# One stream of attention slots over all batches, with queries and keys spread per head by DMA

## The chip, the cores and the metric

The kernel runs on one core of one Trainium2 chip. The metric is the device time of one execution in microseconds (us); lower is better. Of three timed runs the median is 1528.19 us (1526.72 to 1531.44).

## The reference, cut to what matters

```python
h = tok(x[..., 0], W0, W1, Wo)            # relu(x W0') * (x W1'), then Wo': 4 batches x 512 tokens x 256
h = concatenate([cls_tok, h], axis=1)     # one more token: T = 513
h = h + attn(layernorm(h))
h = h + moe(layernorm(h))                 # 64 experts, top 8, and a shared expert

def attn(x):                              # 16 heads of size 16, values of size 32
    q1, q2, k1, k2 = x @ Wq1, x @ Wq2, x @ Wk1, x @ Wk2
    a1 = softmax(causal(q1 k1' / 4)); a2 = softmax(causal(q2 k2' / 4))
    y = (a1 - lam * a2) @ v               # per head; then y normalised over its 32 values
    return (1 - LAMBDA_INIT) * y @ Wc
```

The mask keeps the keys at or before a query. The kernel keeps the class token last, so tokens 0 to 511 fill four blocks of 128 rows (NQ = 4) and the 513th token is the "tail": its queries are scored by themselves.

## The kernel before, in words

The first half of the program (lines up to 1060) does tokens and attention; the second half does routing and experts and begins once the first has drained. Only the first half is changed.

In the first half each engine runs a list of its own, written out by hand, and semaphores tie the lists together. Work is cut into **slots**: slot s of a batch is query block i = s mod 4 of head n = s div 4, so a batch has 64 slots (SLOTS) and the four batches 256. In a slot TensorE (PE) writes the scores of both attentions (`scores`, L996 and the causal mask L998) into one of two bank pairs; VectorE (DVE) takes row maxima (L765); ScalarE (ACT) takes exponentials (L521). The scores of slot s wait for the exponentials of slot s - 2. Later the two attentions are combined (DVE, L776, L_ATT = 4 slots later), turned (PE, L1008, L_TURN = 5), copied out (L760 or L507, one slot after that) and multiplied with the values (PE, L1023, L_PV = 7). DVE then takes the head's result out of the bank (`take_y`, L697), and PE's next head waits for that. Every four heads, `centre`, `spread` and `scale_y` normalise (DVE, with POOL).

Other work is **hosted**: `schedule` puts pieces of one bank each into free half-slots: the token layers of the next batch (x, gu, to, xh, qkt), its query and key projections (qk, L890), this batch's values (v, L905), the tail (tt, tv, ty) and the output projection of the batch before (yt, pc).

The projections hold 4 heads in 128 partitions, split into a high and a low float32r part (`qs`, `ks`). A head's scores want another layout: 128 rows made of both attentions, four high/low pairings and 16 dimensions. The pieces **rp** make it: per head, two matmuls by selection matrices `sel` for the queries and two for the keys (L916, 512 columns each), two copies on ACT (L474) and one on DVE (L643) into `q4` and `k4`, which have two buffers.

Each batch ends by itself: seven slots without scores of its own drain the lags, then the next batch starts. The tail's scores (L964, 32 matmuls) are made in that drain, through banks 0 and 1. For batch 0 they stand ahead of the first slot. Batches 1 and 2 are one loop body.

SyncE (SP) issues DMAs in program order: constants, weights, x, the stores of h for batch 0, then eight DMAs that fill the experts' pages `x_pages` (L331), and later loads of x and stores of h and o.

Of the kernel before, what the change touches and what calls it, by code (L numbers as in the profile page):

```python
# [27 lines left out]
def vit_layer(nc, x, cls_tok, W0, W1, Wo, Wq1, Wq2, Wk1, Wk2, Wv, Wc, lq1, lk1, lq2, lk2,  # L28
# [41 lines left out]
    ys = nc.dram_tensor("y_rows", [YR, D], F32, kind="Internal").ap()  # L70

# [11 lines left out]
    with ExitStack() as ctx:  # L83
# [3 lines left out]
        def sem(name):  # L87
# [8 lines left out]
        sel = sb("sel", [P, 2, 2, HG, P], F32R)  # L96
# [10 lines left out]
        lam_in = sb("lam_in", [P, 4, H, HS])  # L107
# [25 lines left out]
        q4 = sb("q4", [P, 2, 2, S], F32R)  # L133
        k4 = sb("k4", [P, 2, S], F32R)
        v = sb("v", [P, NR, H * VD])
# [34 lines left out]
            qk_ps hi_sb lo_sb qkt_ps qkt_hi qkt_lo qblk_sb v_ps v_sb rp_ps rpq_sb rpk_sb  # L170
# [5 lines left out]
         qk_ps, hi_sb, lo_sb, qkt_ps, qkt_hi, qkt_lo, qblk_sb, v_ps, v_sb, rp_ps, rpq_sb, rpk_sb,  # L176
# [3 lines left out]
         ) = (sem(n) for n in names)  # L180


        TP = 4
        YB = 6
        BG = 7
# [4 lines left out]
        L_ATT, L_TURN, L_PV = NQ, NQ + 1, NQ + 3  # L190
        last_slot = SLOTS - 1 + L_PV

        TAIL_SLOT = SLOTS + NQ - 1

        PACE = 0.9

        NORM_Y = 3
# [4 lines left out]
        w1_raw = flat[:, EC * D:2 * EC * D].rearrange("p (c d) -> p c d", c=EC)  # L202
        wo_raw = flat[:, 2 * EC * D:2 * EC * D + DC * DE].rearrange("p (c d) -> p c d", c=DC)
# [19 lines left out]
        def schedule(first, last):  # L223


            at = [[] for _ in range(2 * (last_slot + 1))]
            for n in range(1, H):
                at[2 * (NQ * n - 3) + 1].append(("rp", 2 * n, 0))
                at[2 * (NQ * n - 2)].append(("rp", 2 * n + 1, 0))
            free = [2 * sl + half for sl in range(TAIL_SLOT) for half in range(2)  # L230
                    if (sl % NQ, half) in ((0, 0), (0, 1), (1, 0), (2, 1)) and (sl < SLOTS or half == 1)]

            todo = [("v", i, 0, 4, 0) for i in range(NQ)]

            todo += [(kind, i, -1, {"yt": 1, "pc": 4}[kind], 2 * NORM_Y) for kind, i in projection_pieces]
            todo += [("v", NQ, 0, 4, 0), ("tt", 0, 0, 2, 0), ("tv", 0, 0, 10, 0), ("ty", 0, 0, 2, 0)]
            todo += [(kind, i, 1, {"x": 1, "gu": 4, "to": 4, "xh": 1, "qkt": 15}[kind], 0)
                     for kind, i in token_pieces()]

            todo += [("qk", j, 1, 4, 2 * (NQ * (HG * (j // 2 + 1) - 1) - 1)) for j in range(2 * NG)]  # L240
            total = sum(job[3] for job in todo)
            done = 0
            stats_from = 0
            for kind, i, t, share, first_half in todo:
                if kind == "xh":

                    first_half = stats_from + 2 * NQ
                pace = PACE * 2 * TAIL_SLOT * done / total
                k = min(f for f in free if f >= max(first_half, pace))
                free = [f for f in free if f > k]  # L250
                done += share
                if kind == "to":
                    stats_from = k
                if not (first and t < 0) and not (last and t > 0):
                    at[k].append((kind, i, t))
            if not last:
                at[2 * SLOTS].append(("rp", 0, 1))
                at[2 * SLOTS + 2].append(("rp", 1, 1))
            return at

        prologue = ([(k, i, 0) for k, i in token_pieces()] + [("qk", j, 0) for j in range(2 * NG)]
                    + [("rp", 0, 0), ("rp", 1, 0)])

        plan = schedule(False, False)
        slot_of = {piece: k // 2 for k, at_k in enumerate(plan) for piece in at_k}
        last_piece = [piece for at_k in plan for piece in at_k][-1]


        centre_slot = [0] + [NQ * HG * k + L_PV for k in range(1, NG)]
        centre_slot[0] = min(c for c in range(slot_of[("ty", 0, 0)] + 1, SLOTS)  # L270
                             if all(abs(c - other) >= NQ for other in centre_slot[1:]))

        turn_of = [sum(c < centre_slot[k] for c in centre_slot) for k in range(NG)] + [NG]
        norm_rows = [slot_of[("xh", i, 1)] - 1 for i in range(NR)]

        def bank_of(k):


            return {(0, 1): 1, (1, 1): 3}.get((k // 2 % NQ, k % 2), BG) if k < 2 * SLOTS else BG

# [8 lines left out]
        def left(kind, i, t):  # L289
            return {"x": (x_sb, t * DC + (i + 1)), "gu": (hid_sb, t * GU + (i + 1)), "to": (h_sb, t * NR + (i + 1)),  # L290
                    "xh": (xht_sb, t * NR + (i + 1)), "qk": (lo_sb, t * (2 * NG) + (i + 1)), "qkt": (qkt_lo, t + 1),
                    "v": (v_sb, t * NR + (i + 1)), "tt": (tt_sb, t + 1), "tv": (tm_sb, t + 1), "ty": (ty_sb, t + 1),
                    "rp": ((rpq_sb, rpk_sb)[i % 2], t * H + (i // 2 + 1)),
                    "yt": (yt_sb, t * NR + (i + 1)), "pc": (pc_sb, t * NR + (i + 1))}[kind]
# [7 lines left out]
        def _(sp):  # L302
# [16 lines left out]
            def store(b, ready, src, dst, done):  # L319
                for i in range(NR):  # L320

                    sp.wait_ge(ready, b * NR + (i + 1))
                    sp.dma_start(dst[bass.ds(b * T + P * i, rn[i]), :], src[0:rn[i], i, :]).then_inc(done, 16)


            sp.wait_ge(x_ps, DC)
            load_x(sp, 1)
            store(0, h_sb, h, h_dram, h_out)
# [4 lines left out]
            sp.wait_ge(x_ps, 2 * DC)  # L333
            load_x(sp, 2)
            store(1, h_sb, h, h_dram, h_out)
            with sp.Fori(1, B - 2) as b:
                sp.wait_ge(x_ps, b * DC + 2 * DC)
                load_x(sp, b + 2)
                store(b - 1, pc_sb, o, o_dram, o_out)
                store(b + 1, h_sb, h, h_dram, h_out)  # L340
            store(B - 3, pc_sb, o, o_dram, o_out)
            store(B - 1, h_sb, h, h_dram, h_out)
            store(B - 2, pc_sb, o, o_dram, o_out)
            store(B - 1, pc_sb, o, o_dram, o_out)
# [6 lines left out]
        def _(pool):  # L351
# [34 lines left out]
            def head_scale(b, k):  # L386

                m = 1 if k == 0 else P
                pool.wait_ge(yc_sb, b * NN + (turn_of[k] + 1))
                nc.gpsimd.tensor_tensor(ysq[0:m, :, :], y[0:m, :, :], y[0:m, :, :], ALU.mult).then_inc(ysq_sb, 1)  # L390
                pool.wait_ge(yvar_sb, b * NN + (turn_of[k] + 1))
                nc.gpsimd.tensor_tensor(yrs[0:m, :], ysum[0:m, 1, :], neg_half[0:m, :], ALU.pow).then_inc(yrs_sb, 1)

            def batch(b, first, last):

                if not first:
                    head_scale(b - 1, NG)
                todo = [(centre_slot[k], k) for k in range(NG)]
                if not last:
                    todo.append((slot_of[("to", NR - 1, 1)], None))  # L400
                for _, k in sorted(todo, key=lambda e: e[0]):
                    if k is None:
                        norm_scale(b + 1)
                    else:
                        head_scale(b, k)

            norm_scale(0)
            batch(0, True, False)
            with pool.Fori(1, B - 1) as b:
                batch(b, False, False)  # L410
            batch(B - 1, False, True)
            head_scale(B - 1, NG)

        @block.scalar
        def _(act):
# [9 lines left out]
            def piece(kind, i, t, bank):  # L425
# [12 lines left out]
                elif kind == "xh":  # L438
                    act.wait_ge(xht_ps, t * NR + (i + 1))

                    wait(act, v_ps, t * NR)
                    nc.scalar.copy(xt[:, :, P * i:P * i + rn[i]],
                                   src[:, 0:DC * rn[i]].rearrange("p (c n) -> p c n", c=DC)).then_inc(xht_sb, 1)
                elif kind == "qk":
# [3 lines left out]
                    wait(act, rp_ps, t * (2 * H) - 2 * H + 2 * HG * (g + 1))  # L448
# [11 lines left out]
                elif kind == "v":  # L460
# [3 lines left out]
                    wait(act, pv_ps, t * SLOTS)  # L464
                    wait(act, tv_ps, t)
                    nc.scalar.copy(v[0:m, i, :], src[0:m, :]).then_inc(v_sb, 1)
                elif kind == "rp" and i % 2 == 0:
                    n = i // 2
                    act.wait_ge(rp_ps, t * (2 * H) + (i + 1))

                    wait(act, s_ps, t * SLOTS + NQ * (n - 1))
                    for m in range(2):
                        rows = slice(4 * HS * m, 4 * HS * (m + 1))
                        q = nc.scalar.copy(q4[rows, n % 2, m, :], src[rows, :])  # L474
                    q.then_inc(rpq_sb, 1)
# [6 lines left out]
                elif kind == "pc":  # L482
                    act.wait_ge(pc_ps, t * NR + (i + 1))
                    nc.scalar.copy(o[0:rn[i], i, :], src[0:rn[i], 0:D]).then_inc(pc_sb, 1)

            def tail_exp(b):
# [3 lines left out]
                nc.scalar.activation(pt[:, :], ps[0:TC, 0:2, :].rearrange("p k n -> p (k n)")[:, 0:T], ACT.Exp,  # L490
# [7 lines left out]
            def batch(b, first, last):  # L498
                at = schedule(first, last)
                for s in range(last_slot + 1):  # L500
# [24 lines left out]
                    if s == TAIL_SLOT + 1 and not last:  # L525
                        tail_exp(b + 1)
# [1324 lines left out]
```

## Time and profile before

| | us |
|---|---|
| median of three runs | 1528.19 |
| the profiled execution's own time | 1542.45 |
| its span in the trace | 1540.5 |
| PE busy, share of the span | 1209.7, 79% |
| DVE busy | 921.9, 60% |
| ACT busy | 760.2, 49% |
| POOL busy | 422.8, 27% |

"Busy" is the time in which an engine has an instruction under way. Matmuls overlap and their ends are modelled, so the pace of matmuls is read from start to start. PEclk is the granted clock of TensorE: 1.00 is 2.4 GHz, 0.50 is 1.2 GHz.

### The profile page before, as it was taken

How to read it: one execution, taken by the hardware profiler on the slowest of the kernel's cores; microseconds unless marked ns; L12 is line 12 of the kernel's file. 1: busy time of each engine (PE TensorE's matmuls, PEld its weight loads, DVE VectorE, ACT ScalarE, POOL GpSimd, SP SyncE). 2: the span in 40 equal slices, each digit the busy share in tenths (PEclk: the TensorE clock that was granted, in tenths of full speed). 3: DMA queues.
4: the chain of work that ended last, by engine and by line, in shares of the span. 5: the costliest groups of instructions: out<-in, count | busy, mean ns of one | idle time of the engine just before them, and what ended most of it. 6: DMA issues, size and time to landing. Idle time of an engine off the chain costs nothing. (4 is left out here: it accounts for less than half of the span.)

```text
span 1540.5 us, 23811 instructions
## 1 busy us (share of the span) xinstructions
PE 1209.7 (79%) x6408; PEld 923.9 (60%) x6408; DVE 921.9 (60%) x2560; ACT 760.2 (49%) x2127; POOL 422.8 (27%) x436
## 2 busy tenths in 40 slices
PE   6889989899999899988898994754153499978771
PEld 5556776666776677776666773533132387766661
DVE  4347775665767566767559772888801144456667
ACT  2156554465545474546456651243131377766671
POOL 0000110101111101111102111177775276655551
PEclk9889978898969898969899766587676799999996
DMA  9893000002000000000000003822224755666555
GB/s 219 272 351 128 22 8 1 1 1 69 11 5 1 2 15 1 15 1 1 1 14 1 1 1 104 267 98 109 106 109 137 235 166 177 181 219 188 188 164 195
DMA packets 121336, 145.78 MB, mean 95 GB/s; under 512 B 28922, under 2 KB 108417, under 8 KB 119182
## 3 DMA queue, kind: packets, MB, share of 16 engines
q1 hardware_dynamic: 103306, 107.74, 23.1%
q0 software_dynamic: 15616, 34.72, 6.2%
q10 hardware_dynamic: 2312, 2.10, 0.4%
q8 instruction: 45, 0.74, 0.2%
q14 instruction: 57, 0.47, 0.1%
HBM read 76.78 MB, written 76.07 MB: 99 GB/s over the span
## 5 line engine op out<-in xcount | busy, mean ns | idle before, releaser
L521 ACT ACTIVATE pr<-ps,negm 128x128 f32<-128x128 f32 (+3 forms) x512 | 265.7, 525 | 197.2 <-DVE negm L765 195.8
L765 DVE TENSOR_REDUCE negm<-ps 128x2 f32<-128x256 f32 (+3 forms) x256 | 209.5, 820 | 103.9 <-PE ps L998 103.6
L1317 POOL DMA_INDIRECT y_rows<-x2t x192 | 190.2, 991 | 142.1 <-ACT x2t L1391 74.1
L390 POOL TENSOR_TENSOR ysq<-y 128x512 f32<-128x512 f32 (+1 forms) x20 | 20.8, 1038 | 757.6 <-DVE y L715 757.6
L1023 PEld LDWEIGHTS ps<-v,att_t 128*128 128x128 f32 x1280 | 198.5, 220 | 47.1 <-issue 34.6
L1023 PE MATMUL ps<-v,att_t 128*128 128x32 f32 x1280 | 198.2, 290 | 19.2 <-DVE yraw L697 15.3
L996 PE MATMUL ps<-k,q 128*128 128x128 f32 (+3 forms) x512 | 194.8, 440 | 12.8 <-ACT q L474 4.9
L1310 POOL DMA_INDIRECT x_pages<-wres,slot x136 | 131.5, 967 | 66.2 <-issue 36.5
L1382 ACT COPY hsh<-wres 128x512 f32 x192 | 118.8, 619 | 62.6 <-issue 60.0
L1008 PE MATMUL ps<-ident,pr 128*128 128x128 f32 x640 | 133.5, 311 | 17.1 <-DVE pr L776 17.1
L1798 PE MATMUL ps<-hsh,hid 128*128 128x256 f32 x384 | 129.9, 421 | 16.4 <-DVE hid L1644 12.6
L776 DVE SCALAR_TENSOR_TENSOR pr<-pr,coef 128x128 f32<-128x128 f32 (+3 forms) x256 | 139.3, 545 | 2.3
L1785 PE MATMUL ps<-ident,x2t 128*128 128x128 f32 x384 | 81.9, 297 | 69.7 <-DMA x2t<-x_pages 69.5
L996 PEld LDWEIGHTS ps<-k,q 128*128 128x128 f32 x512 | 112.1, 221 | 38.2 <-issue 20.2
L1639 DVE COPY x2t<-ps 128x256 f32<-128x256 f32 x192 | 80.8, 421 | 81.9 <-PE ps L1785 78.6
L1785 PEld LDWEIGHTS ps<-ident,x2t 128*128 128x128 f32 x384 | 72.3, 199 | 94.5 <-issue 55.0
L998 PE MATMUL ps<-causal,identb 128*128 128x128 bf16 x512 | 123.8, 247 | 0.0
L1792 PE MATMUL ps<-x2t,hsh 128*128 128x128 f32 x768 | 123.0, 285 | 0.1
L1644 DVE TENSOR_TENSOR hid<-x2t 128x128 f32<-128x128 f32 x192 | 56.2, 293 | 106.5 <-ACT x2t L1387 98.5
L1008 PEld LDWEIGHTS ps<-ident,pr 128*128 128x128 f32 x640 | 96.5, 185 | 21.6 <-DVE pr L776 21.1
L1792 PEld LDWEIGHTS ps<-x2t,hsh 128*128 128x128 f32 x768 | 107.8, 203 | 0.6 <-DVE x2t L1639 0.5
L521 ACT ACTIVATION_READ_ACCUMULATOR pr<-ps,negm 128x1 f32 x512 | 101.5, 198 | 0.0
(267 smaller groups left out, 2069.6 us busy)
## 6 DMA issues: line engine op xcount, KB each, us to landing
x_pages<-empty_row SPq DMA_DIRECT2D x8, 3264.0 KB, 25.4
x2t<-x_pages SPq DMA_DIRECT2D x192, 128.5 KB
xraw<-in_x_dram SPq DMA_DIRECT2D x4, 2048.0 KB, 9.2
wres<-in_L_ffn_up_w_dram SPq DMA_DIRECT2D x8, 1024.0 KB, 11.9
wres<-in_L_ffn_down_w_dram SPq DMA_DIRECT2D x8, 1024.0 KB, 12.2
wsh<-y_rows SPq DMA_DIRECT2D x6, 1024.0 KB, 5.3
work<-y_rows SPq DMA_DIRECT2D x6, 1024.0 KB
wres<-y_rows SPq DMA_DIRECT2D x4, 1024.0 KB, 9.0
```

Of the source, the lines that this page charges most:

```text
L521: e = nc.scalar.activation(pr[:, n % 2, m, po[i]:po[i] + nk], score_view(i)[:, m, :], ACT.Exp, bias=negm[:, n % 2, i, m:m + 1], accum_out= ...
L765: nc.vector.tensor_reduce(negm[:, n % 2, i, :], score_view(i), AX_X, ALU.max, negate=True).then_inc(max_sb, 1)
L776: nc.vector.scalar_tensor_tensor(out=pr[:, n % 2, 0, cut], in0=pr[:, n % 2, 1, cut], scalar=coef[:, n % 2, i:i + 1], in1=pr[:, n % 2, 0, cut],
L996: nc.tensor.matmul(dst[:, m, :], q4[:, n % 2, m, P * i:P * (i + 1)], k4[:, n % 2, 0:nk], start=True, stop=False)
L998: last = nc.tensor.matmul(dst[:, m, P * i:nk], identb[:, :], causal[:, :], start=False, stop=True)
L1008: last = nc.tensor.transpose(ps[:, TP + c % 2, P * j:P * (j + 1)], pr[:, n % 2, 0, po[i] + P * j:po[i] + P * (j + 1)], ident[:, :])
L1023: last = nc.tensor.matmul(ps[:, YB, VD * i:VD * (i + 1)], att_t[:, po[i] + P * j:po[i] + P * (j + 1)], v[:, j, VD * n:VD * (n + 1)], start ...
L1310: nc.gpsimd.indirect_dma_start(xs[:, :], bass.IndirectOffsetOnAxis(slot[0:m, t, j:j + 1].bitcast(U32), 0), xc[0:m, k, j, :], None).then_in ...
L1317: nc.gpsimd.indirect_dma_start(ys[:, :], bass.IndirectOffsetOnAxis(xg[:, u, IDW:IDW + 1].bitcast(U32), 0), y[:, i % WB, :], None, bounds_c ...
L1785: last = nc.tensor.transpose(ps[:, u % 2, P * c:P * (c + 1)], xg[:, u, c:D:DC], ident[:, :])
L1792: last = nc.tensor.matmul(ps[:, 2 + u % 2, 0:P], wst[:, u % WB, I * c:I * (c + 1)], xgt[:, u % 2, c, :], start=(c == 0), stop=(c == DC - 1))
L1798: nc.tensor.matmul(ps[:, 4 + u % 2, 0:D], hid[:, u % 2, :], wst[:, u % WB, DC * I:WC], start=True, stop=True).then_inc(down_ps, 1)
```

## The change

- The four batches become one stream of 256 slots, with no drain between them and no loop; the lags become L_ATT 5, L_TURN 7, L_PV 10. The program stops draining at END = 270.
- rp, `sel` and their copies go. SP stores each piece qk's high and low halves to a DRAM scratch (`split_store`: 4 DMAs of 128 x 512 x 4 bytes) and, two heads ahead, loads the head in its new layout (`head_load`: 3 DMAs, 512 KB together), after all stores issued so far have landed. `q4` and `k4` get three buffers.
- On SP, the first stores and loads stand behind the eight fills of `x_pages`.
- The tail's scores of batch b move into slot 11 of the same batch, through banks 6 and 7; the values v get two buffers and are made in the batch before, or ahead of the stream for batch 0.
- `hosted` puts at most one piece into a slot. On DVE `take_y` stands first in its slot, and DVE's and ACT's copies of the turned block belong to the slot of its turn.

```diff
+    head_dram = nc.dram_tensor("head_scratch", [2, 2, NG, HG, 2, 4, HS, S], F32, kind="Internal").ap()
...
-        sel = sb("sel", [P, 2, 2, HG, P], F32R)
...
-        q4 = sb("q4", [P, 2, 2, S], F32R)
-        k4 = sb("k4", [P, 2, S], F32R)
-        v = sb("v", [P, NR, H * VD])
+        QB = 3
+        q4 = sb("q4", [P, QB, 2, S], F32R)
+        k4 = sb("k4", [P, QB, S], F32R)
+        v = sb("v", [P, 2, NR, H * VD])
...
-        L_ATT, L_TURN, L_PV = NQ, NQ + 1, NQ + 3
-        last_slot = SLOTS - 1 + L_PV
-        TAIL_SLOT = SLOTS + NQ - 1
+        L_ATT, L_TURN, L_PV = NQ + 1, NQ + 3, NQ + 6
+        TAIL_SLOT = 11
+        PROJECT = L_PV + 4
+        END = B * SLOTS + L_PV + NQ
...
+        def hosted():
+            early = [("x", c, 1) for c in range(DC)] + [("gu", k, 1) for k in range(GU)]
+            middle = [(kind, i, -1) for kind, i in projection_pieces] + [("to", i, 1) for i in range(NR)]
+            tail = [("tt", 0, 0), ("tv", 0, 0), ("ty", 0, 0)]
+            late = ([("xh", i, 1) for i in range(NR)] + [("qkt", 0, 1)] + [("qk", j, 1) for j in range(2 * NG)]
+                    + [("v", i, 1) for i in range(NR)])
+            free = [sl for sl in range(SLOTS) if abs(sl - TAIL_SLOT) > 1]
+            todo = early + middle + tail + late
+            at, last_to = {}, 0
+            for j, (kind, i, dt) in enumerate(todo):
+                earliest = j * (SLOTS - 2) / len(todo)
...
+                sl = min(f for f in free if f >= earliest)
+                free = [f for f in free if f > sl]
+                at[sl] = (kind, i, dt)
...
+            def split_store(b, j):
+                g, qk = divmod(j, 2)
+                sp.wait_ge(lo_sb, b * (2 * NG) + (j + 1))
...
+                for c in range(4):
+                    part = c // 2 if qk == 0 else c % 2
+                    sp.dma_start(head_dram[b % 2, qk, g, :, :, c, :, :].rearrange("j m d n -> (j m) d n"),
+                                 (qs, ks)[qk][:, part, g, 0:S].bitcast(F32)).then_inc(split_out, 16)
+
+            def head_load(n):
+                b, g, j = n // H, n % H // HG, n % HG
+                sp.wait_ge(split_out, 64 * splits)
+                wait(sp, s_ps, NQ * (n - QB + 1))
+                for m in range(2):
+                    sp.dma_start(q4[4 * HS * m:4 * HS * (m + 1), n % QB, m, :].bitcast(F32),
+                                 head_dram[b % 2, 0, g, j, m].rearrange("c d n -> (c d) n")
+                                 ).then_inc(head_in[n % QB], 16)
+                sp.dma_start(k4[:, n % QB, :].bitcast(F32),
+                             head_dram[b % 2, 1, g, j].rearrange("m c d n -> (m c d) n")).then_inc(head_in[n % QB], 16)
...
             for k in range(0, PAGES, PAGES // 8):
                 sp.dma_start(xs[P * k:P * (k + PAGES // 8), :].rearrange("(k p) n -> p k n", p=P),
...
+            for j in range(2 * NG):
+                split_store(0, j)
+                splits += 1
+                if j == 1:
+                    for n in range(QB):
+                        head_load(n)
+            for sl in range(B * SLOTS):
+                n = sl // NQ + QB - 1
+                if sl % NQ == 0 and QB <= n < B * H:
+                    head_load(n)
...
-                elif kind == "rp":
-                    n, qk = divmod(i, 2)
-                    g, j = divmod(n, HG)
-                    src = (qs, ks)[qk]
-                    pe.wait_ge(lo_sb, t * (2 * NG) + (2 * g + qk + 1))
-                    for part in range(2):
-                        last = nc.tensor.matmul(dst, sel[:, qk, part, j, :], src[:, part, g, 0:S],
-                                                start=(part == 0), stop=(part == 1))
-                    last.then_inc(rp_ps, 1)
...
+            for sl in range(END):
+                if sl < B * SLOTS:
+                    scores(sl)
+                if 0 <= sl - L_TURN < B * SLOTS:
+                    turn(sl - L_TURN)
+                if sl % SLOTS == TAIL_SLOT and sl < B * SLOTS:
+                    tail_scores(sl // SLOTS, sl)
+                if sl in piece_at:
...
+                    run(*piece_at[sl], PIECE_BANK[sl % NQ])
+                if 0 <= sl - L_PV < B * SLOTS:
+                    values(sl - L_PV)
```

## Rows read from the trace of the kernel before

**Rows 1.** The page: granted clock and DMA share in 40 equal slices.

```profile
PE   6889989899999899988898994754153499978771
DVE  4347775665767566767559772888801144456667
ACT  2156554465545474546456651243131377766671
PEclk9889978898969898969899766587676799999996
DMA  9893000002000000000000003822224755666555
```

**Rows 2.** Engines by stretch: prologue, four batches up to their last scores, drain.

```profile
core 0: us, PE busy (x) PEld busy (x) DVE busy (x) ACT busy (x) POOL busy (x), PEclk, DMA share, GB/s
0.00:87.00 87.00, 65.80 (x251) 47.78 (x251) 31.32 (x116) 17.60 (x45) 5.09 (x21) 0.92 0.91 257
...
86.84:299.68 212.84, 192.98 (x1063) 144.82 (x1064) 143.86 (x322) 116.11 (x356) 17.18 (x10) 0.89 0.24 76
299.68:524.05 224.37, 205.02 (x1126) 154.28 (x1127) 147.26 (x329) 119.12 (x364) 21.19 (x12) 0.89 0.05 15
524.05:748.42 224.37, 206.23 (x1125) 154.54 (x1126) 146.23 (x327) 119.09 (x364) 21.12 (x12) 0.89 0.02 6
748.42:911.90 163.48, 148.08 (x841) 111.12 (x842) 123.42 (x263) 104.10 (x326) 19.68 (x10) 0.87 0.01 4
911.90:952.00 40.10, 27.38 (x123) 22.83 (x122) 10.08 (x28) 7.45 (x18) 5.21 (x9) 0.66 0.05 18
```

**Rows 3.** TensorE's waits from 87 to 952 us: total, times, longest.

```profile
PE ps L1008 <- DVE pr L776: 17.1, 36, 1.2
PE ps L1023 <- DVE yraw L697: 15.3, 29, 1.1
```

**Rows 4.** Timeline of PE around rp, at 2.4 GHz, then 1.2 GHz.

```profile
336.69 0.71 PE L916 MATMUL ps<-qs,sel 128*128 128x512 f32 x2
337.24 0.34 PE L996 MATMUL ps<-k,q 128*128 128x384 f32 x1
...
432.24 1.20 PE L916 MATMUL ps<-ks,sel 128*128 128x512 f32 x2
433.24 0.26 PE L1023 MATMUL ps<-v,att_t 128*128 128x32 f32 x1
```

**Rows 5.** Groups by line and shape: rp's copies, and others the sum uses.

```profile
L474 ACT CAST q<-ps 64x512 fp32r<-64x512 f32 x128 | 74.0, 578 | 16.5 <-PE ps L916 15.4
L643 DVE CAST k<-ps 128x512 fp32r<-128x512 f32 x64 | 43.8, 684 | 3.2 <-PE ps L916 3.2
L765 DVE TENSOR_REDUCE negm<-ps 128x2 f32<-128x512 f32 x64 | 44.0, 688 | 33.8 <-PE ps L998 33.8
L697 DVE TENSOR_TENSOR yraw<-ps,rc 128x128 f32<-128x128 f32 x64 | 18.2, 285 | 9.5 <-PE ps L1023 9.2
```

**Rows 6.** Engines in four heads of batch 3 that host nothing but rp.

```profile
835.66:843.93 8.27, 6.87 (x54) 5.61 (x52) 7.63 (x16) 6.30 (x20) 0.00 (x0) 1.00 0.00 1
843.93:851.46 7.53, 6.89 (x54) 5.61 (x52) 6.89 (x15) 6.30 (x20) 0.00 (x0) 1.00 0.00 0
860.62:872.54 11.92, 10.58 (x53) 8.63 (x52) 8.13 (x17) 6.68 (x21) 0.00 (x0) 0.65 0.00 1
872.54:884.27 11.73, 11.73 (x52) 10.02 (x51) 7.30 (x15) 6.52 (x20) 0.00 (x0) 0.50 0.00 1
```

**Rows 7.** Engines in the drain between two batches, three times.

```profile
281.00:300.00 19.00, 16.68 (x101) 14.63 (x100) 9.54 (x23) 6.91 (x18) 0.00 (x0) 0.85 0.00 1
503.00:524.00 21.00, 16.60 (x99) 14.44 (x97) 9.79 (x23) 6.92 (x18) 0.00 (x0) 0.81 0.01 3
729.00:748.00 19.00, 16.68 (x95) 14.44 (x94) 8.74 (x22) 6.91 (x18) 0.00 (x0) 0.82 0.00 1
```

**Rows 8.** Timeline of PE and DVE: second qk piece done, qk's pace, tail's scores.

```profile
67.50 0.69 DVE L620 SCALAR_TENSOR_TENSOR ks<-ps,ks 128x512 fp32r<-128x512 f32 x1 [1.57 <-ACT ks L450]
...
70.10 1.88 PE L890 MATMUL ps<-xt,wq 128*128 128x512 f32 x4
...
71.82 1.88 PE L890 MATMUL ps<-xt,wk 128*128 128x512 f32 x4
...
79.61 5.65 PE L964 MATMUL ps<-ks,qblk 128*128 128x512 f32 x32 [1.56 <-DVE k L643]
86.84 0.47 PE L996 MATMUL ps<-k,q 128*128 128x128 f32 x1 [1.58 <-ACT pt L490]
...
510.58 6.61 PE L964 MATMUL ps<-ks,qblk 128*128 128x512 f32 x32
```

**Rows 9.** Timeline of SP's queue: what it issues, from when, for how long.

```profile
5.38 14.21 SPq L313 DMA_DIRECT2D wq<-in_L_attn_Wq_dram  x4
19.64 5.84 SPq L313 DMA_DIRECT2D wk<-in_L_attn_Wk_dram  x4
26.87 0.47 SPq L317 DMA_DIRECT2D wc<-in_L_attn_Wc_dram  x1
...
47.97 62.96 SPq L331 DMA_DIRECT2D x_pages<-empty_row  x8
148.40 0.38 SPq L299 DMA_DIRECT2D xraw<-in_x_dram  x1
```

**Rows 10.** Engines, clock, DMA share and GB/s around the end of the page fills.

```profile
105.00:115.00 10.00, 8.95 (x53) 7.04 (x53) 7.63 (x16) 7.86 (x26) 0.00 (x0) 0.83 1.13 351
115.00:125.00 10.00, 8.72 (x67) 7.35 (x67) 9.10 (x17) 7.35 (x24) 0.00 (x0) 1.00 1.10 343
125.00:135.00 10.00, 9.93 (x52) 4.97 (x50) 4.92 (x13) 6.05 (x19) 0.00 (x0) 1.00 0.04 12
```

**Rows 11.** DMA issues: count, size of each, median from issue to landing.

```profile
x_pages<-empty_row SPq DMA_DIRECT2D x8, 3264.0 KB, 25.4
xraw<-in_x_dram SPq DMA_DIRECT2D x4, 2048.0 KB, 9.2
wv<-in_L_attn_Wv_dram SPq DMA_DIRECT2D x1, 512.0 KB, 5.0
```

More of the change, by code:

```diff
@@ L221, in vit_layer @@
             projection_pieces += ([("yt", i + 1)] if i + 1 < NR else []) + [("pc", i)]
[L223 to L244, printed above, removed]
-                if kind == "xh":
[L247 to L251, printed above, removed]
-                if kind == "to":
[L253 to L258, printed above, removed]
-            return at
@@ L261, in vit_layer @@
-        prologue = ([(k, i, 0) for k, i in token_pieces()] + [("qk", j, 0) for j in range(2 * NG)]
[L262 to L271, printed above, removed]
@@ L388, in head_scale @@
                 m = 1 if k == 0 else P
-                pool.wait_ge(yc_sb, b * NN + (turn_of[k] + 1))
+                pool.wait_ge(yc_sb, turn_of[b, k] + 1)
                 nc.gpsimd.tensor_tensor(ysq[0:m, :, :], y[0:m, :, :], y[0:m, :, :], ALU.mult).then_inc(ysq_sb, 1)
-                pool.wait_ge(yvar_sb, b * NN + (turn_of[k] + 1))
+                pool.wait_ge(yvar_sb, turn_of[b, k] + 1)
                 nc.gpsimd.tensor_tensor(yrs[0:m, :], ysum[0:m, 1, :], neg_half[0:m, :], ALU.pow).then_inc(yrs_sb, 1)
[L394 to L405, printed above, removed]
-            norm_scale(0)
[L408 to L412, printed above, removed]
+            norm_scale(0)
+            for sl in range(END):
+                if sl in centre_at:
+                    head_scale(*centre_at[sl])
+                b, s = divmod(sl, SLOTS)
+                if s == stats_done and b + 1 < B:
+                    norm_scale(b + 1)
         @block.scalar
@@ L462, in piece @@
                     act.wait_ge(v_ps, t * NR + (i + 1))
[L464 to L475, printed above, removed]
+                    wait(act, pv_ps, (t - 1) * SLOTS)
+                    wait(act, tv_ps, t - 1)
+                    nc.scalar.copy(v[0:m, t % 2, i, :], src[0:m, :]).then_inc(v_sb, 1)
                 elif kind == "yt":
@@ L836, in _ @@
             pe.wait_ge(consts_in, 5 * 16)
[L837 removed]
+            pe.wait_ge(setup, 5)
             def take_waits(dst):
@@ L954, in piece, with bank_free, tail_scores @@
                     last.then_inc(pc_ps, 1)
-            def tail_scores(b):
-                wait(pe, exp_sb, b * SLOTS)
+            before = {}
+            def bank_free(bank):
+                if before.get(bank) is not None:
+                    ready, value = left(*before[bank])
+                    pe.wait_ge(ready, value)
+                    before[bank] = None
+            def tail_scores(b, sl):
+                bank_free(BG)
+                wait(pe, attt_odd, (sl - L_TURN + 1) // 2)
                 pe.wait_ge(qblk_sb, b + 1)
                 pe.wait_ge(lo_sb, b * (2 * NG) + 2 * NG)
-                for a, z, bank in ((0, S, 0), (S, T + 1, 1)):
+                for a, z, bank in ((0, S, BG), (S, T + 1, TP[1])):
                     for g in range(NG):
```

386 lines of the change are left out of this document (168 added, 218 removed).

## The prediction

> **What bounds the kernel now.** I read the page's slices first [rows 1]: PE stands at eight and nine tenths from the third slice to the twenty-second, DVE at five to seven, ACT at four to six, and DMA is at its limit only up to about 120 us and then almost nothing until the experts begin. Then the stretches [rows 2]: the first scores start at 86.84 us, batches take 212.8, 224.4, 224.4 us, the last one 163.5 us to its last scores, and 40 us follow until the second half. In a middle batch PE is busy 205 of 224 us, DVE 147, ACT 119. So the attention half is set by PE, at a mean granted clock of 0.89. The chain that ended last is no help here: it begins to matter after 952 us, in code that is not changed. Third, PE's waits [rows 3]: the two largest are for the combined block (17.1 us) and for DVE to empty the values' bank (15.3 us), 8 us a batch together. That is the reserve that longer lags can reach; the rest of PE's time is work.
>
> **rp goes: PE.** At 2.4 GHz two matmuls of rp take 336.69 to 337.24 = 0.55 us, at 1.2 GHz 432.24 to 433.24 = 1.00 us [rows 4]. A mean clock of 0.89 is 78% of the time at the one level and 22% at the other: 0.65 us a pair, two pairs a head, 32 a batch, 20.8 us a batch. ACT loses two casts a head (32 x 0.578 = 18.5 us a batch), DVE one (16 x 0.684 = 10.9 us) [rows 5]. A middle batch then has DVE at 147.3 - 10.9 = 136 us and ACT at 101 us, both far under the roughly 196 us that come out below, so in batches full of hosted pieces PE stays the bound and its 20.8 us come off whole.
>
> In heads that host nothing the cover is thinner [rows 6]. One takes 7.53 us at 2.4 GHz with PE and DVE both busy 6.89: without rp DVE still has 6.2, so I take 0.65 off, not 1.1. At 1.2 GHz a head takes 11.73 us with PE busy throughout, and all 2.0 us go.
>
> **No drain between batches.** The drain's work stays; it is the idle in it that goes. PE is busy 16.7, 16.6 and 16.7 of 19, 21 and 19 us [rows 7]: 2.3, 4.4 and 2.3 us, 3 us each. The tail's scores move with their price, 5.65 us at 2.4 GHz and 6.61 us across both levels [rows 8], plus the part of the tail's maximum and exponential that PE then waits for; I take 1.5 us. In batches 0 to 2 this replaces what the drain held; batch 3 gets it new: 8 us.
>
> **Longer lags.** They can save 0 to 8 us a batch [rows 3]. But the new order also puts DVE's take of a head and both copies ahead of the maximum in a slot, behind PE's turn and values of that same slot. I take half, 4 us.
>
> So batches 0, 1 and 2: 20.8 + 3 + 4 = 28 us off each, 84 us. Batch 3: of its 16 heads I count 5 with pieces at 1.3 us (6.5), 7 bare ones at 0.65 (4.6) and 4 at 1.2 GHz at 2.0 (8), 19 us off; five v pieces go to batch 2, at the pace of a qk piece (1.72 us [rows 8]) 8.6 us off (batch 2 in turn hands its own to batch 1, and so on to the prologue); the tail adds 8. Net 19 us off, so 144.5. The last drain has ten slots of lag instead of seven: 7 slots and the last normalisation are 40 us now [rows 2], mostly the latter; three thin slots more are about 1 us each, +3.
>
> **The start.** This is the cost. SP issues in program order, and the first stores of heads stand behind the eight fills. Now the fills are issued from 47.97 to 110.93 us [rows 9], and they move 8 x 3264 KB at 351 GB/s until about 125 us: DMA's share falls from 1.10 to 0.04 there [rows 10]. Today nobody needs that queue meanwhile. After the change head 0 does. The second qk piece is ready at 67.50 + 0.69 = 68.2 us [rows 8], but its stores are issued at 111 at the earliest and queue behind the fill. Two stores of 1 MB need 2.1 MB / 351 GB/s = 6 us more: 131. An xraw load of 2 MB lands after 9.2 us of which 6 are its bytes, so some 3.2 us are fixed; for a store already queued I take half, 1.5 us: 132.7. Then three loads are issued (0.4 to 0.5 us each [rows 9], 1.3 us) and 512 KB land in 5.0 us [rows 11]. First scores at 139 us instead of 86.84: **+52 us**. PE has meanwhile done the rest of the projections and the v pieces of batch 0 and stands idle for about 50 us. Bounds: if stores slipped past the queued fill, 111 + 4 (eight issues) + 3 + 1.3 + 5 = 124, +37; if every step costs a full landing, 145, +58.
>
> The Trainium skill, on its page DMA: Bandwidth & Descriptors (Queues, rings and completion order), says that on each DMA engine descriptors are consumed in ring order. By that rule the start is +52, without it +37. The trace agrees so far as SP is held for 63 us by eight fills and for 20 us by eight weight loads before it can issue anything else [rows 9].
>
> **Later loads.** A head's 512 KB land within 5.0 us plus 1.3 of issue, and a 1 MB store ahead of it within 3.2 + 3 us: 12.5 us against two heads, about 22 us. Hidden, so nothing. Thinnest is head 3: six more stores (6.3 MB, 18 us) are ahead of it, landed at about 156, loaded at 163; it is needed at 139 + 3 x 8.5 = 164. I take 0, bound 5 us. If the loads came late in each head, this would be the bound: see below.
>
> **The sum.** 1540.5 + 52 - 84 - 19 + 3 = 1492.5 us of span, 48 less. The profiled execution's own time is 1542.45, and the median of the runs lies 14.3 under it; I take the 48 us off the median: **1480 us**. The likeliest case's own range is 1455 to 1510: +-15 for the start, +-4 us a batch for the lags, +-10 for batch 3.
>
> **Rivals.**
> *The waits go too* (13%). If the even spread of pieces and the lags take the remaining 8 us of waits, and idle around the xh and qkt pieces as well, each full batch loses 10 us more, batch 3 5 us: 1480 - 35 = 1445. For it: those waits are idle time that the new order was free to move. Against: DVE is at its limit in bare heads [rows 6].
>
> *The clock takes it back* (16%). PE has less to do per slot and DVE sets the pace of bare slots; in batch 3 the clock fell to 0.50 right after such heads [rows 6], and a head went from 7.53 to 11.73 us. If the mean falls from 0.89 to 0.84 in batches 0 to 2 (196.4 x 0.89 / 0.84, +11.7 each) and from 0.87 to 0.80 in batch 3 (+12.6): 48 us, all the gain, 1528; half as far, 1504. Against it: the full batches keep PE at over eight tenths even without rp (184 of 196). The Trainium skill, page TensorE: Matmul & The Clock Gate (Part 1: The HAM clock gate), says that the throttled state is the default and that activity releases it, which by this mechanism would bring the time near 1528; the trace agrees as far as its one long slow stretch in batch 3 follows heads bound by DVE.
>
> *DVE behind PE in the slot* (12%), the rival that ends slower. Once a head `take_y` stands first on DVE and waits for the values that PE issues last in that slot; behind it wait the copy, the maximum and then ACT's exponentials, for which PE's scores two slots on wait. From the end of PE's slot: 0.29 + 0.29 + 0.69 [rows 5] and about 1.0 of exponentials, 2.3 us, against one PE slot of about 1.5 us bare or 3 us with a piece. So 0.8 us lost in a bare slot, 0 in a full one; 64 heads at 0.4 us are 26 us. It decides from 0.75 us a head (48 / 64) on; at 1.1 us it is +70, 1550.
>
> *Loads late* (7%): the DRAM trip takes over two heads where eight stores stand in SP's queue, at each batch's end. Four heads 5 us late in three batches, plus 5 at head 3: +65, 1545. Against: 12.5 of 22 us.
>
> The forecast itself has 52%.
>
> **Numbers.** No change that a measurement can tell is within 0.3%, 1523.6 to 1532.8. Faster by more: forecast 52, waits 13, clock's milder part 11: 76%. Same: clock's harder part, 5 and 1 from the hand-off: 6%. Slower: 18%. Range 1440 to 1540: it leaves out about 6% below and 12% above.
>
> **What would show it.** First scores (`scores` matmul) at 139 us, with PE idle from about 85, and DMA full without a gap from 48 to past 131; the store's issue behind the fills. Batch periods of 185, 196, 196 and 144 us; no PE idle of 2 us at a batch's start. No wait of PE's scores on a load after head 3. Clock 0.87 to 0.90 in the full batches. PE's waits for the combined block near zero, and for yraw smaller. I am wrong if the stores reach DRAM before 125 us, if the mean clock falls under 0.85, or if PE waits over 0.75 us a head for exponentials.

## The result, and the profile after

The runs of the kernel before are the three above and one more.

| | before | after |
|---|---|---|
| median of the runs, us | 1529.82 | 1632.15 |
| ratio, 95% interval | | 1.066 (1.063 to 1.070) |
| span of the profiled execution | 1540.5 | 1630.0 |
| first scores at | 86.84 | 140.49 |
| batches 0 to 3 | 212.8, 224.4, 224.4, 163.5 | 226.4, 217.4, 221.8, 191.2 |

Slower by 6.6%, where 1480 was forecast. The stretches of after, as in [rows 2]: batch by batch from first scores to the next first scores, the last to its last scores.

```profile
140.49:366.92 226.43, 187.32 (x926) 140.27 (x927) 127.94 (x289) 95.36 (x318) 17.11 (x10) 0.76 0.34 114
366.92:584.36 217.44, 196.45 (x1062) 150.21 (x1062) 135.36 (x312) 100.65 (x332) 21.04 (x12) 0.82 0.28 93
584.36:806.14 221.78, 198.79 (x1062) 151.87 (x1062) 135.51 (x312) 100.59 (x332) 21.03 (x12) 0.82 0.25 81
806.14:997.29 191.15, 176.96 (x842) 145.65 (x843) 117.20 (x261) 85.03 (x294) 19.67 (x10) 0.61 0.14 44
```

PE has 64 matmuls fewer in a middle batch, yet is busy nearly as long as in [rows 2]: the granted clock is 0.82 instead of 0.89, and 0.61 instead of 0.87 in batch 3. A mean of 0.61 is 78% of the stretch at 1.2 GHz. Busy time times clock estimates the work in us at 2.4 GHz: in batch 3 it was 148.08 x 0.87 = 129, and is 176.96 x 0.61 = 108. There is less work, and it takes longer. The slices of the page, as in [rows 1], show it too, and show PE idle in the third and fourth slice:

```profile
PE   6815599879998888988898998474442299977881
...
PEclk9866776698886878958757655667775699999996
DMA  8995411243111431213412110462222845566655
```

PE's waits of the whole run, as in [rows 3], and the wait of DVE that has grown most (9.2 us in [rows 5]):

```profile
DVE yraw L673 <- PE ps L961: 200.1, 62, 7.4
...
PE ps L931 <- DMA k<-head_scratch: 83.2, 5, 54.7
...
PE ps L931 <- ACT pr L523: 38.1, 55, 2.0
```

The wait for the combined block (17.1 us) is gone, as forecast. In its place scores (L931) wait 55 times for exponentials (15 times and 3.2 us in all before), and five times for a head's load: once at the start (54.7 us) and four times later (28.5 us). The timeline of PE and DVE at one head of batch 1 shows the first kind: PE issues the values (L961) last in a slot, only then does DVE take the head (L673), copy a block (L741) and reach the slot's maximum (L746); the exponential (L523) ends late, and PE stands 1.29 us at the scores two slots on.

```profile
393.87 0.98 PE L961 MATMUL ps<-v,att_t 128*128 128x32 f32 x8
...
394.88 0.29 DVE L673 TENSOR_TENSOR yraw<-ps,rc 128x128 f32<-128x128 f32 x1 [1.41 <-PE ps L961]
...
395.09 0.55 DVE L741 COPY att_t<-ps 128x384 f32<-128x384 f32 x1
...
395.56 0.68 DVE L746 TENSOR_REDUCE negm<-ps 128x2 f32<-128x512 f32 x1
...
396.27 0.47 ACT L523 ACTIVATE pr<-ps,negm 128x256 f32<-128x256 f32 x1 [2.55 <-DVE negm L746]
...
397.34 0.49 PE L931 MATMUL ps<-k,q 128*128 128x512 f32 x1 [1.29 <-ACT pr L523]
```

The start, as in [rows 9]: SP's queue around the first stores, the DMA engines just after SP had issued them, and PE's first scores.

```profile
110.79 11.47 SPq L319 DMA_DIRECT2D head_scratch<-qs  x4
122.30 4.14 SPq L319 DMA_DIRECT2D head_scratch<-ks  x4
136.09 1.16 SPq L327 DMA_DIRECT2D q<-head_scratch  x2
```

```profile
125.00:135.00 10.00, 0.00 (x0) 0.00 (x0) 0.00 (x0) 0.00 (x0) 0.00 (x0) 0.50 0.53 203
```

```profile
140.49 0.44 PE L931 MATMUL ps<-k,q 128*128 128x128 f32 x1 [54.71 <-DMA k<-head_scratch]
```

Head 3 of batch 0, and the first heads of batches 1 and 2, in PE's timeline:

```profile
185.80 0.45 PE L931 MATMUL ps<-k,q 128*128 128x128 f32 x1 [15.49 <-DMA k<-head_scratch]
```

```profile
366.92 0.44 PE L931 MATMUL ps<-k,q 128*128 128x128 f32 x1 [4.64 <-DMA k<-head_scratch]
```

```profile
584.36 0.45 PE L931 MATMUL ps<-k,q 128*128 128x128 f32 x1 [3.88 <-DMA k<-head_scratch]
```

Two bare heads of batch 3 of after, to set beside [rows 6]: 10.7 us each, PE busy to the brim at 1.2 GHz, DVE only 59%.

```profile
953.38:964.10 10.72, 10.51 (x47) 9.03 (x47) 6.30 (x14) 5.22 (x19) 0.00 (x0) 0.50 0.15 50
964.10:974.80 10.70, 10.48 (x47) 9.01 (x47) 6.28 (x14) 5.20 (x19) 0.00 (x0) 0.50 0.17 50
```

### The profile page after: what moved, and what is told of

Its sections match the earlier page's. It is cut to its first block and busy times, and to the rows that moved or that the text cites. A ratio compares the mean times of both kernels' runs of the same rounds, so it can differ in the third digit from the quotient of the medians.

```text
span 1630.0 us, 22495 instructions
## 1 busy us (share of the span) xinstructions
PE 1220.8 (75%) x6152; PEld 947.1 (58%) x6152; DVE 872.9 (54%) x2463; ACT 686.4 (42%) x1999; POOL 422.7 (26%) x436
## 5 line engine op out<-in xcount | busy, mean ns | idle before, releaser
L523 ACT ACTIVATE pr<-ps,negm 128x128 f32<-128x128 f32 (+3 forms) x512 | 266.0, 527 | 264.9 <-DVE negm L746 262.8
L931 PE MATMUL ps<-k,q 128*128 128x128 f32 (+3 forms) x512 | 222.3, 491 | 136.5 <-DMA k<-head_scratch 83.2
L746 DVE TENSOR_REDUCE negm<-ps 128x2 f32<-128x256 f32 (+3 forms) x256 | 208.5, 815 | 95.5 <-PE ps L933 95.1
L961 PEld LDWEIGHTS ps<-v,att_t 128*128 128x128 f32 x1280 | 226.5, 249 | 36.7 <-issue 34.0
L961 PE MATMUL ps<-v,att_t 128*128 128x32 f32 x1280 | 216.9, 309 | 0.0
L931 PEld LDWEIGHTS ps<-k,q 128*128 128x128 f32 x512 | 128.9, 253 | 146.8 <-issue 84.5
L946 PE MATMUL ps<-ident,pr 128*128 128x128 f32 x640 | 147.3, 339 | 2.8 <-ACT pt L493 2.4
L757 DVE SCALAR_TENSOR_TENSOR pr<-pr,coef 128x128 f32<-128x128 f32 (+3 forms) x256 | 141.4, 553 | 2.3
L933 PE MATMUL ps<-causal,identb 128*128 128x128 bf16 x512 | 138.2, 273 | 0.0
L673 DVE TENSOR_TENSOR yraw<-ps,rc 128x128 f32<-128x128 f32 x64 | 18.6, 291 | 200.1 <-PE ps L961 200.1
L523 ACT ACTIVATION_READ_ACCUMULATOR pr<-ps,negm 128x1 f32 x512 | 103.0, 201 | 0.0
## 6 DMA issues: line engine op xcount, KB each, us to landing
xraw<-in_x_dram SPq DMA_DIRECT2D x4, 2048.0 KB, 11.1
```

The lines of the kernel that those rows point to most:

```text
L523: e = nc.scalar.activation(pr[:, n % 2, m, po[i]:po[i] + nk], score_view(i)[:, m, :], ACT.Exp, bias=negm[:, n % 2, i, m:m + 1], accum_out= ...
L746: nc.vector.tensor_reduce(negm[:, n % 2, i, :], score_view(i), AX_X, ALU.max, negate=True).then_inc(max_sb, 1)
L757: nc.vector.scalar_tensor_tensor(out=pr[:, n % 2, 0, cut], in0=pr[:, n % 2, 1, cut], scalar=coef[:, n % 2, i:i + 1], in1=pr[:, n % 2, 0, cut],
L931: nc.tensor.matmul(dst[:, m, :], q4[:, n % QB, m, P * i:P * (i + 1)], k4[:, n % QB, 0:nk], start=True, stop=False)
L933: last = nc.tensor.matmul(dst[:, m, P * i:nk], identb[:, :], causal[:, :], start=False, stop=True)
L946: last = nc.tensor.transpose(ps[:, TP[c % 2], P * j:P * (j + 1)], pr[:, n % 2, 0, po[i] + P * j:po[i] + P * (j + 1)], ident[:, :])
```

## The experiments

Ratios are to runs of the kernel before on the same chip. The four runs of section One share a chip, so do dead_matmuls, no_rp_dead_matmuls, old_lags and mended, and so do own_waits, own_waits_dead_last and before_dead; 1.066 for after is from another. A difference between groups is therefore one of two ratios, each with its own interval. "of after" means the edit was made on the changed kernel.

### One: the order in a slot, the fills, and rp alone

**take_late** (of after):

```diff
             for sl in range(END):                      # vector
-                c = sl - L_PV
-                if 0 <= c < B * SLOTS and c % NQ == NQ - 1:
-                    take_y(c // NQ)
...
+                c = sl - L_PV                           # after the maximum, ahead of coefs
+                if 0 <= c < B * SLOTS and c % NQ == NQ - 1:
+                    take_y(c // NQ)
```

> The changed kernel with one edit: DVE takes a head's result (take_y) after the slot's maximum and just ahead of the coefficients, not first in its slot. Theory A (DVE behind PE in the slot, which then lets the clock fall): the 1.28 us idle of PE before scores once a head goes, PE's waits for exponentials fall from 38 us to under 15, the time at 1.2 GHz falls from 443 us of the 857 us of the stream to under 350, and the time falls from 1632 to 1560-1600 us. Theory B (PE has too little work without rp, and the clock falls whatever the order): the waits shrink, the time at 1.2 GHz stays over 400 us and the time stays within 1610-1632.

Measured: 1.040 (1.038 to 1.043) against 1.066, some 40 us off by the ratios and 34 by the medians. PE's waits for exponentials fell to 17 us, DVE's for the values from 191 to 61 us. The stretches of take_late, and two of PE's waits behind the start:

```profile
354.80:566.79 211.99, 191.74 (x1061) 148.99 (x1062) 137.81 (x312) 101.69 (x332) 21.04 (x12) 0.84 0.29 95
...
779.61:961.22 181.61, 170.29 (x842) 141.86 (x843) 120.76 (x262) 85.86 (x294) 19.67 (x10) 0.63 0.15 46
```

```profile
PE ps L931 <- DMA k<-head_scratch: 54.1, 7, 15.5
PE ps L931 <- ACT pr L523: 17.0, 26, 2.6
```

The hand-off is a cause: the time comes out at the upper end of theory A's range. The time at 1.2 GHz, worked out from the clock of each of the four stretches, falls from 416 us to 360; that is 56 us less, where A wanted over 90. The clock rises only from 0.82 to 0.84 and from 0.61 to 0.63. So the hand-off is not the whole of the clock's fall. In the four stretches together PE is busy 31 us less (760 to 729) and idle only 5 us less (97 to 92), because the faster stream waits 54.1 us for loads instead of 28.5.

**max_exp_first** (of after): DVE does the maximum, `take_y`, then its copy; ACT the exponentials, then its copy, then the piece.

```diff
             for sl in range(END):                      # scalar
+                (exponentials of slot sl)
                 (copy of the turned block)
                 (hosted piece)
-                (exponentials of slot sl)
```

> The changed kernel with maxima and exponentials put first in each slot: DVE does the maximum, then take_y, then its copy of the turned block; ACT does the exponentials, then its copy, then the hosted piece. Theory A: at least what take_late gives and 10-30 us more, 1535-1590 us. Theory B: within 1610-1632 us. A third way: the copies and pieces now come later and PE waits for turned blocks or banks instead, then no faster than take_late.

Measured: 1.062 (1.057 to 1.067), no different from after by the intervals and worse than take_late: the third way. PE's waits for exponentials are down to 9.6 us, but it now waits 12.3 us for hosted hid_tok halves (3.3 in take_late) and 11.1 us at the tail's scores. Together that is some 13 us more than in take_late, of 31 us between the two medians; the rest is not assigned.

**fills_spread** (of after): the eight fills leave the place ahead of the first stores.

```diff
-            for k in range(0, PAGES, PAGES // 8):
-                sp.dma_start(xs[P * k:...])
             for sl in range(B * SLOTS):
+                if sl in (6, 14, 22, 30, 38, 66, 74, 82):
+                    (one fill)
```

> The changed kernel with the eight fills of x_pages taken out from ahead of the heads' first stores and issued one at a time in slots 6, 14, 22, 30, 38, 66, 74 and 82. If the start was held by the fill as predicted: first scores near 88-92 us instead of 140.5, and 40-50 us off, 1582-1595 us. If a fill of 9.5 us ahead of a head's load makes it late, the gain is less by up to 10 us for each of five heads.

Measured: 1.030 (1.025 to 1.035) against 1.066, some 55 us off, a little more than expected. It is what the start gives back: first scores at 85.4 us instead of 140.5, and 855 us for the four stretches as against 857. Head 3's wait stays, at 13.5 us.

**before_without_rp** (of before): two heads' layouts are made a batch, all heads use them, and the semaphore counts follow. The output is not the reference's.

```diff
-            for n in range(1, H):
+            for n in range(1, 2):
                 at[2 * (NQ * n - 3) + 1].append(("rp", 2 * n, 0))
```

> The kernel before with rp left out for heads 2 to 15 of each batch: their scores use the queries and keys of heads 0 and 1, so the output is not the reference's. No DMA, old lags, old drains. If rp's PE time comes off and the clock holds (the prediction's step): 14/16 of 83 us less, 1455-1470 us, mean clock 0.87-0.90. Theory B (less work on PE, lower clock): the mean clock of batches 1 and 2 falls to 0.80-0.84 and the time comes out at 1490-1530 us.

Measured: 0.973 (0.970 to 0.976), 41 us of the kernel before where rp's 20.8 us a batch give 73 for 14 of 16 heads. Its stretches, batch 1 and batch 3:

```profile
287.65:498.86 211.21, 193.01 (x1071) 146.53 (x1071) 138.39 (x316) 103.34 (x336) 21.00 (x12) 0.87 0.05 16
...
707.39:863.98 156.59, 151.43 (x784) 118.97 (x784) 115.83 (x249) 87.73 (x296) 19.67 (x10) 0.72 0.01 4
```

The time is in theory B's range, the clock of the full batches above it: they lose 12 to 16 us each (18 were to come), batch 3 only 7, at a clock of 0.72 instead of 0.87. With no DMA for the heads, no new order and the old lags, taking PE's work away lowers the clock. Busy time times clock is 151.43 x 0.72 = 109 us in batch 3, the same work as in after, which was busy 177 us with it.

### Two: is it the missing work, or the idle?

**no_rp_dead_matmuls** (of before_without_rp) and **dead_matmuls** (of after) put dead work, whose result is overwritten, on PE alone:

```diff
                 dst = score_view(i)
+                if i == NQ - 1:
+                    for m in range(4):
+                        nc.tensor.matmul(dst[:, m % 2, :], q4[...], k4[...], start=True, stop=True)
                 for m in range(2):
```

> The kernel before without rp for heads 2 to 15 (output not the reference's), with four dead 512-column matmuls a head as in dead_matmuls. Time before_without_rp is 0.973 of the kernel before. If activity sets the clock: ratio 0.972-0.982, mean clock back at 0.87-0.89 in batches 1 and 2. If PE's work counts in full: back to 0.995-1.01.

> The changed kernel with four dead matmuls of 512 columns a head (the scores of block 3, written twice more and overwritten), about as much PE work as rp was, and no other work. If the clock is given by how busy PE is, the stream's 443 us at 1.2 GHz shrink towards 300 and the added work (64 x 4 x 0.22 = 55 us at 2.4 GHz) costs less than 20 us: 1620-1650 us. If the clock is lost through the idle ahead of scores and not through missing work, the share at 1.2 GHz stays and the time grows by 60-80 us: 1690-1710 us.

Measured: no_rp_dead_matmuls 0.978 (0.971 to 0.985), against 0.973 without; dead_matmuls 1.069 (1.060 to 1.077), against 1.066. In both, 55 us of PE work at 2.4 GHz cost nothing that can be told from zero by the ratios; the four stretches of their traces are 16 and 12 us longer. Batches 1 and 3 of no_rp_dead_matmuls:

```profile
287.65:501.80 214.15, 199.03 (x1135) 150.94 (x1135) 138.60 (x315) 103.41 (x336) 21.00 (x12) 0.91 0.05 16
...
711.97:877.90 165.93, 155.24 (x848) 118.81 (x848) 115.06 (x248) 88.70 (x298) 19.67 (x10) 0.82 0.01 4
```

The clock goes from 0.87 to 0.91 and from 0.72 to 0.82. So the clock follows PE's work, and it gives back most of what the work costs. The work did not just fit into idle time: in the four stretches PE's idle stays at 51 us in before_without_rp and in no_rp_dead_matmuls, and goes only from 97 to 92 us in after and dead_matmuls, while its busy time grows by 16 and 18 us for 55 us of work.

There is a second reading. PE's idle in the four stretches is 73 us in the kernel before. Of the 48 us that they lose without rp, 22 are this idle, and it stays away when dead work takes rp's place. So nearly half of the gain did not come from PE's work at all, but from something else that goes with rp: its copies on ACT and DVE, or the places that it takes.

**before_dead** (run later, of before): the same dead work on the whole kernel before.

> The kernel before with four dead 512-column matmuls a head added, 55 us of PE work at 2.4 GHz. As the prediction had it (PE is the bound, clock fixed at 0.89): ratio 1.035-1.045. If the clock rises with PE's activity: some of it is paid back, ratio 1.00-1.02, and the time at 1.2 GHz falls from 190 us of the stretch to under 130.

Measured: 1.022 (1.015 to 1.029), 34 of the 55 us added, a little above the second range. The clock is 0.93 in the full batches and 0.96 in batch 3, and the stretches' time at 1.2 GHz falls to 108 us, as the second range has it. That there was less left to give back than in the other two is the likely reason for the dearer work; no run tests it.

**old_lags** (of after):

```diff
-        L_ATT, L_TURN, L_PV = NQ + 1, NQ + 3, NQ + 6
+        L_ATT, L_TURN, L_PV = NQ, NQ + 1, NQ + 3
```

> The changed kernel with the lags of before (L_ATT 4, L_TURN 5, L_PV 7), all else as changed. The prediction gave longer lags 0 to 4 us a batch: then this is 0-16 us slower than the changed kernel, 1632-1648 us, with PE waiting for the combined block again. If lags do nothing or cost, 1615-1632 us.

Measured: 1.090 (1.084 to 1.097), 37 us slower than after, twice the expected bound. In the new order the old lags make PE wait for the combined block (L757) 109 times:

```profile
PE ps L946 <- DVE pr L757: 90.8, 109, 2.7
```

```profile
367.91:600.70 232.79, 195.87 (x1061) 150.81 (x1062) 137.06 (x312) 102.07 (x332) 21.03 (x12) 0.84 0.27 87
```

In this batch 1 PE idles 37 us, against 21 us in after, and the clock is 0.84 against 0.82. So more idle in short waits did not by itself lower the clock here. The waits for exponentials are down from 38 to 4 us in this run, and that may be why; the two were not taken apart.

### Three: mending the change

**mended** (of after) = take_late + fills_spread + half the stores (each half once; q and k loads read them twice, six DMAs a head) + a load waits for its own group's stores only.

> Four edits together on the changed kernel: take_y later in its slot, fills spread through the stream, each half stored once (half the stores; the loads read it twice, six DMAs a head), a head's load waits for its own group's stores only. Sum of parts if they add: 34 (take_late) + 50 (fills) + 15.5 (the wait of head 3) + 30 (loads late at the batches' ends): 1500-1525 us against 1632, and no wait for a load over 2 us. If the six DMAs a head clog SP instead, waits on loads stay and it is 1540-1560 us.

Measured: 1.040 (1.034 to 1.046), 1601.81 us: a miss, slower than both ranges, though of the second kind. Its batch 0, then two rows of SP, the same pair of loads early and later; in after a pair with twice the bytes takes 1.1 us:

```profile
87.63:344.79 257.16, 189.44 (x927) 144.88 (x927) 130.41 (x289) 96.56 (x318) 17.11 (x10) 0.73 0.40 137
```

```profile
76.19 1.20 SPq L331 DMA_DIRECT2D q<-head_scratch  x2
...
92.78 3.76 SPq L331 DMA_DIRECT2D q<-head_scratch  x2
```

Batch 0 takes 257 us, and PE waits 109 us for loads in all. The first pair is issued at 0.60 us each, the later one at 1.9 us each: the form alone does not make the issue slow; what is under way at the time has a part in it. From 86 to 98 us, while such loads are issued without a break, the DMA share is only 0.13 (50 GB/s), as much as 2 of 16 engines give. The repeating source has an outermost dimension of 2, and the change's stores, at a share of 0.53, have one of 8 on the DRAM side; that the one sets the other fits both, but no run varies it.

**own_waits** (of after) keeps the change's stores and loads:

```diff
-                sp.wait_ge(split_out, 64 * splits)
+                sp.wait_ge(split_done[g % 3], 128 * (2 * b + 1 + g // 3 if g % 3 == 0 else b + 1))
...
+                if j in (3, 5):                        # between the first stores
+                    head_load(QB + j // 2 - 1)
```

with take_late and fills_spread. Each store adds to the semaphore of its own group. The code is cut here to its two main places.

> The changed kernel with take_y later, fills spread, stores and loads as in the change (four stores and three loads), a load waiting for its own group's stores only, and heads 3 and 4 of batch 0 loaded between the first stores. If the parts add: 1.0663 - 0.026 (take_late) - 0.036 (fills_spread) - 0.010 (head 3's wait) - 0.010 to 0.015 (batches' ends) = 0.98-0.985 of the kernel before. If SP's issue time of 5 us a stored piece, not the landing, is what makes loads late, the last two parts stay away: 1.00-1.005.

Measured: **0.987 (0.981 to 0.994)**, 1510.54 us beside 1535.17 of the kernel before: just above the first range. The version is 1.3% faster than the kernel before, by an interval that leaves out 1, and 7% faster than after. Head 3's wait is gone; 24 us of waits for loads stay: 6 us at each later batch's first head, where SP needs 5 us to issue a stored piece, and 5 and 1 us in batch 0, where loads stand behind fills. Its stretches:

```profile
86.34:281.45 195.11, 168.96 (x926) 129.02 (x927) 129.40 (x289) 95.58 (x318) 17.11 (x10) 0.86 0.67 218
281.45:483.01 201.56, 187.14 (x1061) 146.61 (x1062) 137.72 (x312) 101.32 (x332) 21.04 (x12) 0.86 0.47 150
...
687.59:869.65 182.06, 167.38 (x842) 139.56 (x843) 120.76 (x262) 85.79 (x294) 19.67 (x10) 0.65 0.15 44
```

Batch 3 is now the sore place: 182 us against 163.5 in the kernel before, at a clock of 0.65. Its work, 167.38 x 0.65 = 109 us, is again that of before_without_rp, which took 157 us.

**own_waits_dead_last** (of own_waits):

```diff
+                if sl >= 3 * SLOTS:
+                    for m in range(4):
+                        (score matmul of block i, attention m % 2, dead)
```

> own_waits with dead matmuls in batch 3 alone: every score matmul of a slot is written twice more and overwritten, some 2.6 us more PE work a head at 2.4 GHz (42 us in 16 heads). If batch 3 is slow because PE is too little busy to be granted 2.4 GHz (150 of its 191 us at 1.2 GHz), the work is paid back by the clock: batch 3 within -25 and +10 us of own_waits. If the clock has another cause, batch 3 grows by 42 us or more, up to 80 at 1.2 GHz.

Measured: 0.988 (0.983 to 0.992), the same as own_waits by the interval. Batch 3 takes 194.7 us, 12.7 more for 42 us of work at 2.4 GHz, just over the first range:

```profile
689.11:883.82 194.71, 181.38 (x1095) 153.88 (x1096) 121.36 (x262) 87.14 (x297) 19.68 (x10) 0.83 0.14 39
```

The clock rises from 0.65 to 0.83. PE is busy 14 us longer for 42 us of work. So the clock is granted by what PE does here too, but this dose does not win time.

## Why the prediction was wrong, point by point

The sum gave batches of 185, 196, 196 and 144.5 us. They took 41, 21, 25 and 47 us more, 135 us, with 1.5 for the start and 1 for the end: the 137 us of span between forecast and result. No single step accounts for it. As far as the edits add, the four stretches of each trace together (857 us in after; not all are shown above) give:

| | us |
|---|---|
| the hand-off (take_late: 857 to 821) | 36 |
| loads that came late (own_waits, which has take_late and fills_spread too: 821 to 783) | 38 |
| rp worth less than its price (before_without_rp) | 23 by the trace, 32 by the ratio |
| the rest, not separated | 29 to 38 |

Of the rest, 24 us can be the waits for loads that stay in own_waits.

- **"I take 0" for later loads: wrong, 38 us.** The term was mis-sized. The prediction let six pieces (6.3 MB) land in 18 us, at the 351 GB/s of the fills. But from 125 to 135 us, behind the fills and with both first pieces issued by 126.4 us, DMA moves at 203 GB/s and a share of 0.53; 6.3 MB at that pace are 31 us. SP issues the six from 141.5 to 170.9 us, 1.25 us for each 256 KB, which is the same pace, and the next load is issued at 176.2, not 163. So head 3 waited 15.5 us, and loads at the batches' ends 4.6, 3.9 and 4.5 us. The price of a piece landed "within 3.2 + 3 us" has the same fault.
- **DVE behind PE in the slot: no term of its own in the sum, 36 us.** The prediction saw the place, held back 4 us of the lags' 8 a batch for it, and gave it a rival of 12%, which had the mechanism. Its size was 0.4 us a head, with 0.8 lost in a bare slot and 0 in a full one. PE stood 38.1 us for exponentials, 0.6 us a head, under the 0.75 that it had named as the sign. These are 18 waits of 1.28 to 1.96 us, full slots among them, and 37 shorter ones. The wait is not the whole price: take_late gained more from PE's shorter busy time (31 us) than from idle.
- **"its 20.8 us come off whole": wrong, 23 to 32 us.** It took the clock of 0.89 as given while the work changed. The isolated step gave 41 us instead of 73, and dead work in rp's place, 55 us at 2.4 GHz, cost little. The rival "the clock takes it back" had the mechanism but priced it at 0.84 and 0.80; it was 0.82 (0.76 in batch 0, which holds head 3's wait) and 0.61. In batch 3 the same 109 us of work, counted at 2.4 GHz, kept PE busy 177 us in after and 151 us in before_without_rp.
- **The start, +52: right in sum, with two errors that cancel in part.** First scores came at 140.5 for 139, and with the fills away at 85.4. The stores were issued at 110.79, as told. They moved at 203 GB/s instead of 351 and were landed by 136.1 instead of 132.7; the loads then took 4.4 us instead of 6.3. DMA was to be full past 131; it fell to a share of 0.53 at about 125. The Trainium skill (DMA: Bandwidth & Descriptors, Queues, rings and completion order) says that each DMA engine consumes descriptors in ring order. The trace agrees: the 2.0 MB that moved from 125 to 135 us, behind the fills, match the two stores' 2.1 MB.
- **Longer lags, 4 us a batch: too small.** old_lags puts them at 9 us a batch, in the new order, which needs them; whether they would help the old order wasn't tried.
- **No drain, 3 us a batch:** PE idled 4 to 5 us at the new boundary for the load in place of the 2.3 to 4.4 us of [rows 7]. Nothing gained.
- **The last drain, +3: right.** From the last scores (997.97 us) to the end are 632.0 us; before, from 911.90 to 1540.5, they are 628.6.

How much of the clock's fall in after comes from missing work and how much from the hand-off's idle stays open: take_late raises it by 0.02, dead work by 0.05 to 0.08, old_lags raises it by 0.02 with more idle, and the load waits were not separated. Why batch 3 at 0.65 in own_waits is 25 us longer than in before_without_rp, with the same work, is open too.

## What to carry to other kernels

Where TensorE is busy but its granted clock lies between its two levels, the clock is a result of the work and no constant: PE work taken away can return as time at 1.2 GHz, as 41 us came here for 73. So cost it from a run in which only that work is gone, and check with dead work how much of the gain was PE's at all. When something is moved to a DMA queue in use, read what already stands in that queue at that time, and take its pace from a transfer of that very form: here stores moved at 203 GB/s where fills moved at 351. An instruction that waits for the last act of another engine in the same slot belongs behind what releases that engine, here the slot's maximum; max_exp_first shows that moving more than that can lose the gain again.

## What the runs showed of the hardware

- Dead matmuls: 55 us of work at 2.4 GHz cost 0.5% and 0.2% by the ratios (intervals of 0.3 to 0.9% about each) in kernels whose clock over the whole run was 0.82 and 0.77, and 2.2% in one at 0.85. A long stretch at 1.2 GHz did not end by PE being busy in it: the two bare heads above are 98% busy by the profile and stay at 0.50, and in before_without_rp PE is 100% busy from 790 to 830 us and stays at 0.50. The Trainium skill (TensorE: Matmul & The Clock Gate, Part 1: The HAM clock gate) says that activity releases the throttle. The dead-work runs agree (0.72 to 0.82, 0.65 to 0.83 in batch 3); in those busy stretches it was not released.
- The time that SP takes to issue a DMA depends on what is under way. A repeating load of 64 KB took 0.60 us early in mended and 1.9 us some 16 us later. A 128 KB load took 0.55 us in after, but two of them took 13.77 us behind a fill in own_waits (from 121.65 us).
- Stores of 256 KB to DRAM in rows of 2 KB moved at 203 GB/s and a DMA share of 0.53 and were issued 1.25 us apart; the fills moved at 351 GB/s. Loads of 256 KB took 0.59 us to issue.
